# Graph layer on one core: adjacency pieces loaded as bf16 by GpSimd's casting DMAs, a fourth buffer pair of e, and left score products two pairs later

## The edit

All pieces of `adj` but the first are now loaded by GpSimd's DMA queue, which turns float32 into bf16 on the way, into seven slots of half the size (`adj_b`, in place of five of `raw`); SyncE's queue keeps the first piece, x, the weights and the stores. The first load that GpSimd issues stands ahead of its four subtractions that make the low part of the first four tiles of x, and waits for the first half of the first piece. The later loads are issued after the denominators' additions. `e_t`, `e_hi` and `e_lo` get four pairs of buffers in place of three. The score products of side 0 for groups 1 to 3 move from pairs 1, 3, 5 to pairs 3, 5, 7, and what uses them moves by one pair.

```diff
-RAW_SLOTS = 5
+RAW_SLOTS = 7
-E_PAIRS = 3
+E_PAIRS = 4
...
-        raw = sb("raw", [P, RAW_SLOTS, BLOCKS, ROWS], F32)
+        adj_b = sb("adj_b", [P, RAW_SLOTS, BLOCKS, ROWS], BF16)
...
-        early = sb_before("early", [P, 6 * d + GC], F32)
+        early = sb_before("early", [P, 6 * d + GC + BLOCKS * ROWS], F32)
...
+        first_adj = early[:, 6 * d + GC:6 * d + GC + BLOCKS * ROWS].rearrange("p (b m) -> p b m", b=BLOCKS)
...
-                    sp.dma_start(raw[:, 0, :, ms], adj_v[0, 0, :, :, ms]).then_inc((first_half_loaded, adj_loaded[0])[i], 16)
-
-            def load_piece(k):
-                c, g = k // GROUPS, k % GROUPS
-                sp.dma_start(raw[:, k % RAW_SLOTS, :, :], adj_v[c, g, :, :, :]).then_inc(adj_loaded[k % RAW_SLOTS], 16)
+                    sp.dma_start(first_adj[:, :, ms], adj_v[0, 0, :, :, ms]).then_inc((first_half_loaded, second_half_loaded)[i], 16)
...
                     load_first_piece()
-                else:
-                    load_piece(g)
...
-            stored = 0
-            for k in range(GROUPS, CHUNKS * GROUPS):
-                if k >= RAW_SLOTS:
-                    pair = (k - RAW_SLOTS) * GROUP // 2 + 1
-                    while stored < LAST * BLOCKS and step_of(stored) + 4 < pair - AHEAD:
-                        store(stored)
-                        stored += 1
-                    sp.wait_ge(adjT_in_psum, pair + 1)
-                load_piece(k)
-            for q in range(stored, T):
+            for q in range(T):
                 store(q)
...
-                words = raw[:, piece % RAW_SLOTS, :, :].rearrange("p b m -> p (b m)").bitcast(BF16)
-                tops = words.rearrange("p (b m two) -> p b m two", b=BLOCKS, two=2)[:, :, :, 1]
+                if piece == 0:
+                    words = first_adj.rearrange("p b m -> p (b m)").bitcast(BF16)
+                    tops = words.rearrange("p (b m two) -> p b m two", b=BLOCKS, two=2)[:, :, :, 1]
+                else:
+                    tops = adj_b[:, (piece - 1) % RAW_SLOTS, :, :]
...
-                if k in (2, 4, 6):
+                if k in (3, 5, 7):
                     spread_s_left(k // 2)
...
-                if k in (5, 7):
-                    row_of_w((k - 3) // 2)
+                if k in (6, 8):
+                    row_of_w(k // 2 - 2)
...
-                if k == CPAIRS:
+                if k == CPAIRS + 1:
                     row_of_w(3)
...
-                if k in (1, 3, 5):
-                    dots(0, k // 2 + 1)
-                if k == 4:
+                if k in (3, 5, 7):
+                    dots(0, k // 2)
+                if k == 6:
                     low_bias()
...
+            def load_piece(n):
+                if n == 1:
+                    pool.wait_ge(first_half_loaded, 16)
+                elif n <= GROUPS:
+                    pool.wait_ge(x_loaded[n - 1], 16)
+                if n > RAW_SLOTS:
+                    pool.wait_ge(adjT_in_psum, (n - RAW_SLOTS) * GROUP // 2 + 2)
+                slot = (n - 1) % RAW_SLOTS
+                pool.dma_start(adj_b[:, slot, :, :], adj_v[n // GROUPS, n % GROUPS, :, :, :]).then_inc(adj_loaded[slot], 16)
+
+            load_piece(1)
             for t in range(GROUP):
                 pool.wait_ge(x_hi_ready, t // 2 + 1)
...
                 add_to_den(k)
+                if k < 3:
+                    load_piece(k + 2)
+                elif k % 2 == 1 and (k + 7) // 2 < CHUNKS * GROUPS:
+                    load_piece((k + 7) // 2)
```

More of the change, by code:

```diff
@@ L132, in build @@
         first_half_loaded = sem("first_half_loaded")
+        second_half_loaded = sem("second_half_loaded")
         adj_loaded = [sem(f"adj_loaded{i}") for i in range(RAW_SLOTS)]
@@ L221, in build @@
         DEN_AT = 300
-        free_raw = [raw[:, (CHUNKS * GROUPS - 5 + i) % RAW_SLOTS, :, :].rearrange("p b m -> p (b m)")
-                    .rearrange("p (i d) -> p i d", d=d) for i in range(2)]
+        free = [adj_b[:, (CHUNKS * GROUPS - 5 + i) % RAW_SLOTS, :, :].rearrange("p b m -> p (b m)").bitcast(F32)
+                .rearrange("p (i d) -> p i d", d=d) for i in range(3)]
         def mix_buf(q):
-            return mix[:, q % 2, :] if q < LAST * BLOCKS else free_raw[0][:, q % BLOCKS, :]
+            return mix[:, q % 2, :] if q < LAST * BLOCKS else free[0][:, q % BLOCKS, :]
         def y_buf(q):
-            return y[:, q % 2, :] if q < LAST * BLOCKS else free_raw[0][:, BLOCKS + q % BLOCKS, :]
+            return y[:, q % 2, :] if q < LAST * BLOCKS else free[1][:, q % BLOCKS, :]
         def out_buf(q):
-            return y_out[:, q % 2, :] if q < LAST * BLOCKS else free_raw[1][:, q % BLOCKS, :]
+            return y_out[:, q % 2, :] if q < LAST * BLOCKS else free[2][:, q % BLOCKS, :]
         def adj_t(u):
@@ L326, in transpose_adj @@
                 elif k == 1:
-                    pe.wait_ge(adj_loaded[0], 16)
+                    pe.wait_ge(second_half_loaded, 16)
                 elif k % 2 == 0:
-                    pe.wait_ge(adj_loaded[piece % RAW_SLOTS], 16 * (piece // RAW_SLOTS + 1))
+                    pe.wait_ge(adj_loaded[(piece - 1) % RAW_SLOTS], 16 * ((piece - 1) // RAW_SLOTS + 1))
                 if k >= 2:
                     pe.wait_ge(aq_ready, 2 * (k - 2) + 2)
-                words = raw[:, piece % RAW_SLOTS, :, :].rearrange("p b m -> p (b m)").bitcast(BF16)
-                tops = words.rearrange("p (b m two) -> p b m two", b=BLOCKS, two=2)[:, :, :, 1]
+                if piece == 0:
[3 more added lines that the diff above has]
+                    tops = adj_b[:, (piece - 1) % RAW_SLOTS, :, :]
                 for i in range(2):
```

## The program it belongs to

```python
type_sum = adj @ x
attn_a = sigmoid(concat([type_sum, x], 1) @ Wa.T + ba)
attn_b = sigmoid(concat([type_sum, x], 1) @ Wb.T + bb)
h = x @ W_sa
scores = (h @ a_sa[0, :256])[:, None] + (h @ a_sa[0, 256:])[None, :]
e = where(adj != 0, exp(-leaky_relu(scores, 0.01)), 0.0)
x_a = (e / (e.sum(1, keepdims=True) + 1e-5)) @ h
x_b = adj @ (x @ W_gcnb) + b_gcnb
out = layernorm(x + sigmoid(attn_a * x_a + attn_b * x_b))
```

## Baseline

| | |
|---|---|
| median of 3 runs | 220.06 us (219.11 to 220.08) |
| the profiled execution | 219.87 us, its span 218.0 us |
| granted TensorE clock, mean | 0.99 |
| busy: TensorE / VectorE / ScalarE / GpSimd | 202.5 / 160.2 / 145.9 / 52.2 us |
| DMA queues, share of 16 engines | GpSimd's queue 35.3%, SyncE's queue 29.5% |

### Its profile

How to read it: one execution, slowest core, us unless ns; L and a number is a source line. 1 busy time by engine, 2 the same in 40 slices (tenths; PEclk the granted TensorE clock), 3 DMA queues, 4 the chain that set the end, 5 groups by cost and what they waited for, 6 DMA issues and landing times.

```text
span 218.0 us, 3496 instructions
## 1 busy us (share of the span) xinstructions
PE 202.5 (93%) x1166; PEld 165.0 (76%) x1166; DVE 160.2 (73%) x396; ACT 145.9 (67%) x262; POOL 52.2 (24%) x77
## 2 busy tenths in 40 slices
PE   6699799999999999999999899999999899999950
PEld 3577588787878888888787688887797788887850
DVE  2649999867696776777766787777766787958672
ACT  2397769687866858577953859578953849484453
POOL 3511111111002423231112323231122323222141
PEclk9999999999999999999999999999999999999995
DMA  5989999999816979495515969745008264555102
GB/s 167 295 301 372 344 278 295 311 311 296 234 51 204 281 145 283 95 270 124 184 36 214 270 145 255 157 97 99 0 29 277 44 119 88 107 114 96 48 0 96
DMA packets 19827, 38.89 MB, mean 178 GB/s; under 512 B 2017, under 2 KB 8033, under 8 KB 19810
## 3 DMA queue, kind: packets, MB, share of 16 engines
q0 software_dynamic: 4608, 16.78, 35.3%
q1 hardware_dynamic: 15202, 21.90, 29.5%
HBM read 19.80 MB, written 2.10 MB: 100 GB/s over the span
## 4 chain that ended last, share of the span: by engine, by line
PE 41%; DVE 26%; issue 15%; ACT 15%; POOL 1%; DMA 1%; POOLq 0%; DVEq 0%; ACTq 0%
PE acc L352 11%; PE acc L368 10%; DVE e_t L642 7%; ACT a_t L479 5%; PE acc L376 5%; PE post_bank L396 5%; ACT aq_t L487 4%; PE tp_bank L337 3%; DVE early L625 3%; DVE e_lo L650 3%; ACT e_hi L494 2%; DVE t_lo L667 2%; DVE gate_products L694 2%; DVE den_parts L656 2%; DVE x_parts L673 1%
## 5 line engine op out<-in xcount | busy, mean ns | idle before, releaser
L352 PE MATMUL acc<-a_t,x_parts 128*128 128x512 f32 x256 | 64.9, 395 | 3.1 <-ACT a_t L479 3.0
L368 PE MATMUL acc<-e_hi,x_parts 128*128 128x512 f32 x256 | 66.6, 402 | 0.0
L642 DVE SCALAR_TENSOR_TENSOR e_t<-w_row,p_col,aq_t 128x512 f32<-128x512 f32 x64 | 45.2, 747 | 22.0 <-ACT aq_t L487 20.3
L352 PEld LDWEIGHTS acc<-a_t,x_parts 128*128 128x128 f32 x256 | 46.8, 189 | 14.3 <-ACT a_t L479 2.0
L368 PEld LDWEIGHTS acc<-e_hi,x_parts 128*128 128x128 f32 x256 | 45.8, 188 | 8.4
L494 ACT ACTIVATE e_hi<-e_t 128x1024 fp32r<-128x1024 f32 x32 | 34.0, 1063 | 22.4 <-DVE e_t L642 21.8
L650 DVE TENSOR_TENSOR e_lo<-e_t,e_hi 128x1024 fp32r<-128x1024 f32 x32 | 39.1, 1221 | 9.2 <-ACT e_hi L494 9.0
L487 ACT ACTIVATE aq_t<-tp_bank,q_col 128x512 f32<-128x512 bf16 x64 | 40.8, 699 | 0.1
L479 ACT ACTIVATE a_t<-tp_bank 128x512 fp32r<-128x512 bf16 x64 | 34.6, 595 | 3.0 <-PE tp_bank L337 2.5
L376 PE MATMUL acc<-e_lo,x_parts 128*128 128x512 f32 x128 | 34.5, 391 | 0.0
L892 POOL DMA_DIRECT2D den_parts<-e_t x24 | 20.9, 870 | 36.4 <-DVE e_t L642 25.1
(11 more groups left out here) (92 smaller groups left out, 179.4 us busy)
## 6 DMA issues: line engine op xcount, KB each, us to landing
den_parts<-e_t POOLq DMA_DIRECT2D x32, 512.0 KB, 5.1
raw<-in_adj_dram SPq DMA_DIRECT2D x15, 1024.0 KB, 11.1
x_sb<-in_x_dram SPq DMA_DIRECT2D x4, 512.0 KB, 9.7
out_dram<-y_out SPq DMA_DIRECT2D x12, 128.0 KB, 1.7
raw<-in_adj_dram SPq DMA_DIRECT2D x2, 512.0 KB, 7.6
out_dram<-raw SPq DMA_DIRECT2D x4, 128.0 KB, 1.7
w_raw<-in_L_gnn_W_sa_dram SPq DMA_DIRECT2D x1, 256.0 KB, 2.8
w_raw<-in_L_gnn_W_gcnb_dram SPq DMA_DIRECT2D x1, 256.0 KB, 10.4
```

The lines of the kernel that those rows point to most:

```text
L352: mm = nc.tensor.matmul(acc[A0 + h][:, :], x_parts[:, part, t, h * P:(h + 1) * P], a_t[:, u % A_SLOTS, :], start=(t == 0 and part == HI), ...
L368: nc.tensor.matmul(acc[E0 + h][:, :], x_parts[:, part, t, h * P:(h + 1) * P], e_hi[:, k % E_PAIRS, i, :], start=(t == 0 and part == HI), s ...
L642: nc.vector.scalar_tensor_tensor(out=e_t[:, k % E_PAIRS, i, :], in0=w_row[:, c, :], scalar=p_col[:, u % T:u % T + 1], in1=aq_t[:, u % AQ_S ...
```

## A guess before measuring

The prediction took TensorE to bound the kernel and summed 219.9 - 1.1 (products moved) + 0.6 (late piece 1) - 0.2 (buffers of e) = 219.2 us, range 217.7 to 221.6.

## Timing with the edit

Slower: a run takes 0.83% more time than it did.

The changed kernel takes 222.12 us (median of 16 runs, 220.13 to 223.16) beside 219.93 us before (16 runs, 219.11 to 220.27): a ratio of 1.0083, 95% interval 1.0057 to 1.0109. It is slower by 0.8%, and its runs spread over 3.0 us where those of before spread over 1.2 us. The traced run took 220.71 us, with a span of 218.9 us, so it is one of the shorter ones.

What follows compares the result with a forecast made beforehand.

Steps and rivals of the forecast that it cites:

- TensorE bounds the kernel from 30 us on: From 30 to 200 us TensorE is almost never idle, so more buffers and less DMA traffic are worth nothing there.
- moving the score products wins 1.1 us: TensorE's 1.61 us gap before the sums at 26.38 us: 1.1 us won, as `e_t` starts earlier on VectorE.
- piece 1 lands at 15 to 18 us and the start costs 0.6 us: At the start, the casting load lands around its transposes' need at 16.12 us; 0.6 us charged for that.
- the subtractions end near 13 to 14 us: At the start, GpSimd's subtractions wait for a load until about 9.6 us; TensorE needs them from about 12 us.
- The slower case named: Casting DMAs at half the estimated rate: piece 1 near 21 us, TensorE idle about 4 us more, 222.3 us; slower's chance 0.25.
- four buffers of e win 0.2 us at the chunks' edges: At the chunks' edges, the deeper buffers of e were counted as 0.2 us gained.

## Looking back

### Why the prediction was wrong

The measured main cause: piece 1, the second piece of `adj`, lands too late on GpSimd's queue. GpSimd issues it at 7.3 to 8.6 us, behind its wait for the first half of the first piece, where SyncE's queue had issued it at 3.7 us, and it lands 10.4 to 11.7 us after that. In three traces of the changed kernel TensorE's first transposes of this piece start at 18.7 to 19.3 us, after waits of 3.20, 0.85 and 2.13 us; in the traces of kernels where the piece was in time they start at 15.9 to 16.9 us. Only about 1 us of this is given back later. With piece 1 alone given back to SyncE's queue, and all other loads still cast by GpSimd, the kernel took 218.91 us, and 218.73 us with GpSimd's subtractions left late as the change has them, where the changed kernel takes 222.12 us. The three traces are of runs of 220.54 to 221.62 us; none of the runs above 222 us, which set the median, is traced.

- **That TensorE bounds the kernel from 30 us on, so that buffers and DMA traffic are worth nothing there: right, within some 0.6 us.** From the sums of pair 3 (the `adj @ x` sums of the fourth pair, at about 25 to 29 us) to the end the three traces of the changed kernel need 191.2 to 191.3 us, the one before 191.6 us. With the casting loads but the second piece in time on SyncE's queue it was 191.8 and 192.2 us, with the moved products alone 191.7 us. So the stream of casts does no great harm there, although GpSimd's queue takes 60.3% of the DMA engines' time in place of 35.3%.
- **That moving the score products wins 1.1 us: right in kind, too small.** Moved alone in the kernel before, they took it from 220.11 to 218.09 us (ratio 0.9908, interval 0.9881 to 0.9934). They and their clip, counted as about 1.5 us, had stood for 1.66 us ahead of `e_t` (20.55 to 22.21 us). The trace shows the whole gap of 1.61 us gone: the scaled `aq_t`, which was to limit next, came in time.
- **That piece 1 lands at 15 to 18 us and the start costs 0.6 us: this is the step that failed, by the time given to the load.** The issue was counted on at about 9.6 us and came earlier, at 7.3 to 8.6 us. But the load took 10.4 to 11.7 us and landed at 19.3, 19.0 and 18.6 us in the three traces. The estimate took the mean rate of GpSimd's queue, 4.8 us for 1 MB, and added little for the loads of x and the weights beside it. With the later of those loads held back until piece 1 was there, it took 6.1 us; so, by one trace of each, sharing the engines made it some 4.5 us later. The cast itself did not: sent through the same queue as float32, the piece took 10.27 us and the kernel 220.80 us. On SyncE's queue the same load was no shorter, 10.1 us, but it was issued 4.9 us earlier. In place of the 0.6 us charged, the changed kernel takes 3.2 to 3.4 us more than with the piece back on SyncE's queue. The Trainium skill (DMA: Bandwidth & Descriptors, section Queues, rings and completion order) says that each DMA engine takes turns between the queues that have work for it, a packet at a time. The 10.64 us beside SyncE's later loads, against 6.1 us without them, agrees, though no run here shows the turns themselves.
- **That the subtractions end near 13 to 14 us, with TensorE needing them from about 12 us on: earlier than said, and not the cause.** They ended at 11.1 to 12.4 us, and in one of the three traces TensorE's weight loads waited 0.30 us for them. What they did is to hold up VectorE's clip of the first scores. In one trace it took 1.75 us in place of 0.17 us, and TensorE waited 3.33 us for it, against 2.01 us in the kernel before; in another it was the next clip, which reaches TensorE through ScalarE. The Trainium skill (SBUF — State Buffer, section Who interferes with whom) says that a `tensor_scalar` of VectorE can enter a mode that needs a port it shares with GpSimd, and that whichever comes second is blocked, while an instruction with one SBUF input outside such a mode is not. The 1.75 us agree, and so do the products with their other operand in PSUM, 0.41 us beside the same subtractions. In all three traces the piece landed after this, so a held clip only made the wait for the piece shorter. Where the piece came in time, with the later loads of x held back, a clip of 2.01 us left TensorE a wait of 0.44 us. With the subtractions put ahead of the load the clips took 0.17 us and the kernel 222.51 us, but the piece then also went out later, at 10.10 us.
- **The slower case named, casting at half rate and 222.3 us: near the time by luck, not by the mechanism.** The piece did not come at 21 us and the rate of casting was not the reason. In the longest of the three traced runs something came on top that this case did not have: the wait of 2.13 us was followed by a granted clock of 0.61, a mean of full and half, for 4 us, and twelve matmuls took 1.6 us more. That this is what makes the runs above 222 us long is likely, but not shown. Of the 16 runs of the changed kernel, nine took 222.0 us or more, all with a mean clock of 0.985 or less; of the other seven, six had 0.987 or more and took 220.3 to 221.3 us. But a low mean clock alone does not make a run long: one of the changed kernel took 220.13 us at 0.979, and one of the kernel before 219.12 us at 0.979.
- **That four buffers of e win 0.2 us at the chunks' edges: not seen.** With piece 1 given back to SyncE's queue all else of the change is still there but for two of the seven slots, and the kernel takes 218.7 to 218.9 us, against 218.09 us for the moved products alone. The intervals of the ratios (0.9922 to 0.9959 and 0.9917 to 0.9960, against 0.9881 to 0.9934) overlap, so the rest of the change is worth nothing or costs a few tenths of a per cent; which, stays open.

What else stays open: issued at 2.79 us, without the wait for the first half of the first piece, the casting load landed at 13.2 us in the one trace, yet the kernel still took a median of 220.58 us, with runs from 218.27 to 221.78 us; and holding back the later loads of x left 220.04 us, with four of ten runs above 223 us. The traces of both are of short runs without a wait for the piece. What the longer runs of both wait for is not shown, and so neither is it whether GpSimd's queue would do for this piece if the load went out early.

### What to carry to other kernels

A load that the critical engine needs early belongs on the queue whose order already puts it ahead of the rest. Moved to another engine's queue it goes out when that engine comes to it, here 3.6 to 4.9 us later, and shares the DMA engines with everything then in flight. So its landing has to be estimated from its new issue and from loads timed beside other traffic (10.1 to 11.7 us here, on either queue), not from one queue's mean rate (4.8 us). Look at the first use of each moved transfer before the steady stretch: here fifteen loads were moved, fourteen cost TensorE's matmuls no wait in any trace of the changed kernel, and the one that was needed at 16 us cost more than the rest of the change won. Read such a cost from when the waiting engine starts again, not from the length of its wait, as another delay ahead of it makes the wait shorter. When a change has several parts, time the part with the plainest mechanism alone: the moved products were worth 2 us by themselves.

### What the runs showed of the hardware that was not expected

- One 1 MB load from HBM took 10.64 us on GpSimd's queue beside SyncE's loads and 6.1 us with the later of those loads held back, while the same load on SyncE's queue, in line, took 10.1 us from an issue 4.9 us earlier and was in time.
- Writing half the bytes did not make a load cheaper for the engines. By the queues' shares, a casting load of 1 MB took about (60.3% of 218.9 us - 35.3% of 218.0 us) / 15 = 3.7 us of all 16 engines, a plain one (29.5% of 218.0 us - 9.1% of 218.9 us) / 15 = 3.0 us. It is an estimate, as it takes everything else on either queue as unchanged.
- A VectorE instruction of 0.17 us on 128x4 elements took 1.69 to 2.01 us beside four back-to-back subtractions of GpSimd, more than two of them long (0.70 us each). In another trace it took 0.67 us beside GpSimd's issuing of the casting load (8.27 to 9.24 us), before the subtractions began.
- A wait of 2.13 us was followed by a lower granted clock (0.61 in the 4 us from 20 us on) in one trace, while 3.20 us in another trace of the same kernel left it at 1.00.
